# Grouped mixtures of experts: two tables of scattered rows, added afterwards, in place of scatters that add

### Which function is being tuned?

```python
probs = jax.nn.softmax(x @ router_weight, axis=-1)
top_p, top_i = jax.lax.top_k(probs, TOP_K)                  # TOP_K = 2
top_p = top_p / jnp.sum(top_p, -1, keepdims=True)
# the choices sorted by expert; at most cap = 640 are kept for each
exp_in = padded_tokens.reshape(N_EXP, cap, H)
act = jax.nn.gelu(jnp.einsum('ech,ehf->ecf', exp_in, moe_w1), approximate=False)
exp_out = jnp.einsum('ecf,efh->ech', act, moe_w2).reshape(N_EXP * cap, H)
weighted = exp_out * padded_probs[:, None]
moe = jnp.zeros((N, H)).at[padded_ids].add(weighted)
return hidden_after_attn + moe.reshape(S, B, H)
...
x = x + 0.5 * _L1_ffn_ref(_layernorm(x), ...)               # stages D and F
```

### What does the change do?

Scatters write without adding, into a `sums` table that has one part for first choices and one for second choices; both are filled with zeros first. A token's row of second-choice flags (`oh2`, 8 columns) is stored beside its gates, so a gathered row is 144 instead of 136 columns wide. Ahead of each eviction an operation on VectorE adds 2,048 to the index of a second choice. There are two semaphores for the scatters, one for even and one for odd experts, and an expert's scatters wait for those two experts earlier. At the end of both stages the two parts are loaded back and added to x on VectorE; stage F stores x to the output.

```diff
-ROW = C + E
+ROW = C + 2 * E
@@ spare rows for empty slots
-    d["spare"][:] = B * T - P + d["slot_of"]
+    d["spare"][:, 0:SB] = 2 * B * T - P + d["slot_of"]
+    d["spare"][:, SB:2 * SB] = d["spare"][:, 0:SB] + CAP
@@ buffers
+        put_row = carve(E * SB).rearrange("p (e i) -> p e i", e=E)
+        big_at[0] = 12288
+        back = [carve(NT * C).rearrange("p (t c) -> p t c", t=NT) for _ in range(2)]
-        sums_d = nc.dram_tensor("sums", (B * T + CAP, C), F32, kind="Internal").ap()
+        sums_d = nc.dram_tensor("sums", (3 * B * T + 2 * CAP, C), F32, kind="Internal").ap()
@@ SyncE's DMAs
-                sp.dma_start(of_tiles(rows_d[:, C:ROW]), gate[:]).then_inc(s_rows, 16)
-                for c in range(B):
-                    sp.wait_ge(s_half, 4 * m + c + 1)
-                    sp.dma_start(of_tiles(sums_d[T * c:T * c + T]), x[:, TB * c:TB * c + TB]).then_inc(s_m0, 16)
+                sp.dma_start(of_tiles(rows_d[:, C:C + E]), gate[:]).then_inc(s_rows, 16)
+                sp.dma_start(of_tiles(rows_d[:, C + E:ROW]), rt[:, 5]).then_inc(s_rows, 16)
+                zeros = mask_row[:, 0:C].unsqueeze(1).broadcast_to((P, NT, C))
+                for i in range(2):
+                    sp.dma_start(of_tiles(sums_d[B * T * i:B * T * i + B * T]), zeros).then_inc(s_m0, 16)
                 weights1(2)
@@
-                if s == stages[-1]:
-                    return
-                sp.wait_ge(s_sum, 16 * SB * E * (m + 1))
+                for v in s_sum:
+                    sp.wait_ge(v, 16 * SB * E // 2 * (m + 1))
+                sp.wait_ge(s_half, 8 * m + 4)
                 for c in range(B):
-                    sp.dma_start(x[:, TB * c:TB * c + TB], of_tiles(sums_d[T * c:T * c + T])).then_inc(s_back[c], 16)
+                    for i in range(2):
+                        rows = sums_d[B * T * i + T * c:B * T * i + T * c + T]
+                        sp.dma_start(back[i][:, TB * c:TB * c + TB], of_tiles(rows)).then_inc(s_back[c], 16)
@@ the output
-            if stages[-1] in "DF":
-                sp.wait_ge(s_sum, 16 * SB * E * (gqa_no[stages[-1]] + 1))
             for c in range(B):
                 if stages[-1] in "DF":
-                    src = sums_d[T * c:T * c + T].rearrange("(p t) c -> p (t c)", t=4)
-                    sp.dma_start(out[c].rearrange("(p t) c -> p (t c)", t=4), src).then_inc(s_out, 16)
-                    continue
-                if stages[-1] in "AC":
+                    sp.wait_ge(s_half, 8 * gqa_no[stages[-1]] + 4 + c + 1)
+                elif stages[-1] in "AC":
@@ GpSimd, scatter(e)
-                        pool.wait_ge(s_m0, 16 * B * (m + 1))
-                    elif k:
-                        pool.wait_ge(s_sum, 16 * SB * k)
+                        pool.wait_ge(s_m0, 32 * (m + 1))
+                    if k >= 2:
+                        pool.wait_ge(s_sum[u], 16 * SB * (k // 2))
...
                             pool.indirect_dma_start(sums_d, bass.IndirectOffsetOnAxis(put_at[:, e, i:i + 1], 0),
-                                                    ey[u][:, i], None, compute_op=ALU.add).then_inc(s_sum, 16)
+                                                    ey[u][:, i], None).then_inc(s_sum[u], 16)
@@ VectorE, place(e, h)
-                    seq(tt(put_at[:, e], tok, spare, ALU.add))
+                    seq(tt(put_row[:, e], tok, spare, ALU.add))
@@ VectorE, evict(e, h)
-                        dve.wait_ge(s_sum, 16 * SB * (k - 1))
+                        dve.wait_ge(s_sum[e % 2], 16 * SB * (k // 2))
+                    seq(V.scalar_tensor_tensor(out=put_at[:, e, b0:b0 + nb], in0=xg[k % 3][:, b0:b0 + nb, C + E + e], scalar=float(B * T),
+                                               in1=put_row[:, e, b0:b0 + nb], op0=ALU.mult, op1=ALU.add))
@@ VectorE, the end of the mixture
-                if not last_stage:
-                    for c in range(B):
-                        dve.wait_ge(s_back[c], 16 * (m + 1))
+                for c in range(B):
+                    dve.wait_ge(s_back[c], 32 * (m + 1))
+                    xs = x[:, TB * c:TB * c + TB]
+                    seq(tt(xs, xs, back[0][:, TB * c:TB * c + TB], ALU.add))
+                    tt(xs, xs, back[1][:, TB * c:TB * c + TB], ALU.add).then_inc(s_half, 1)
+                    dve.wait_ge(s_half, 8 * m + 4 + c + 1)
+                    if not last_stage:
                         stats(x, c)
```

More of the change, by code:

```diff
@@ L52 @@
 AUG = 32
-SLOT_COLS = dict(upto=128, tiles_before=128, slot_no=CAP, expert_is=E, tile_at=1, slot_of=CAP // P, spare=CAP // P)
-ROW = C + E
+SLOT_COLS = dict(upto=128, tiles_before=128, slot_no=CAP, expert_is=E, tile_at=1, slot_of=CAP // P, spare=2 * (CAP // P))
+ROW = C + 2 * E
 HALVES = ((0, 3), (3, 2))
@@ L248, in build @@
         s_fps, s_hid, s_yps, s_ye = sem("s_fps"), sem("s_hid"), sem("s_yps"), sem("s_ye")
-        s_sum = sem("s_sum")
+        s_sum = [sem("s_sum0"), sem("s_sum1")]
         s_back = [sem(f"s_back{c}") for c in range(B)]
@@ L624, in scatter @@
                             pool.indirect_dma_start(sums_d, bass.IndirectOffsetOnAxis(put_at[:, e, i:i + 1], 0),
-                                                    ey[u][:, i], None, compute_op=ALU.add).then_inc(s_sum, 16)
-                pool.wait_ge(s_rows, 16 * (B + 1) * (m + 1))
+                                                    ey[u][:, i], None).then_inc(s_sum[u], 16)
+                pool.wait_ge(s_rows, 16 * (B + 2) * (m + 1))
                 for e in range(3):
@@ L1341, in place @@
                         return
-                    mark(V.scalar_tensor_tensor(out=spare, in0=counted, scalar=float(P), in1=sc["spare"], op0=ALU.is_equal, op1=ALU.mult))
+                    mark(V.scalar_tensor_tensor(out=spare, in0=counted, scalar=float(P), in1=sc["spare"][:, SB * (e % 2):SB * (e % 2) + SB],
+                                                op0=ALU.is_equal, op1=ALU.mult))
                     seq(tt(tok, tok, counted, ALU.add))
                     mark(V.tensor_copy(take_at[:, e], tok))
-                    seq(tt(put_at[:, e], tok, spare, ALU.add))
+                    seq(tt(put_row[:, e], tok, spare, ALU.add))
                     dve.drain().then_inc(s_idx, 1)
```

### What did one profiled run look like?

The page is one execution under the profiler, slowest core; times in us unless marked ns, Lnnn a source line. Parts: engine busy times, 40 slices in busy tenths (PEclk is TensorE's granted clock), DMA queues, the critical chain, the costliest instruction groups (busy, mean ns, idle before and its releaser), DMA issues.

```text
span 1240.3 us, 15859 instructions
## 1 busy us (share of the span) xinstructions
PE 962.2 (78%) x5135; PEld 763.7 (62%) x5135; DVE 821.6 (66%) x2163; ACT 506.9 (41%) x955; POOL 309.8 (25%) x281
## 2 busy tenths in 40 slices
PE   4999999599999799999946648774595835668772
PEld 4788887366666578888843648774242823558672
DVE  6788887578888578888887755420657887655310
ACT  2777775136666457777711105331100110124330
POOL 1000000524322200000020126887100020146885
PEclk9999999679999979999988758887798967659786
DMA  5222230232323022211200105653200000135643
GB/s 145 104 85 68 85 102 1 65 106 78 103 78 86 1 87 69 85 51 51 69 1 0 34 16 122 77 64 33 72 0 1 1 1 0 34 77 83 71 61 57
DMA packets 67243, 72.01 MB, mean 58 GB/s; under 512 B 10852, under 2 KB 51208, under 8 KB 65064
## 3 DMA queue, kind: packets, MB, share of 16 engines
q1 hardware_dynamic: 53032, 60.22, 15.8%
q0 software_dynamic: 14144, 10.95, 9.1%
HBM read 55.16 MB, written 19.14 MB: 60 GB/s over the span
## 4 chain that ended last, share of the span: by engine, by line
PE 58%; DVE 16%; POOL 12%; issue 7%; ACT 3%; DMA 3%; SPq 1%; POOLq 0%; DVEq 0%; ACTq 0%
POOL sums L624 9%; PE psum_all L713 5%; PE psum_all L715 5%; PE psum_all L714 5%; PE psum_all L700 5%; PE psum_all L701 4%; PE psum_all L702 4%; PE psum_all L867 4%; PE psum_all L975 4%; POOL big L612 4%; PE psum_all L887 3%; PE psum_all L855 3%; DVE small L1224 2%; PE psum_all L673 2%; PE psum_all L684 2%
## 5 line engine op out<-in xcount | busy, mean ns | idle before, releaser
L1110 ACT ACTIVATE big<-psum_all,b1T 128x512 f32<-128x512 f32 x256 | 179.4, 701 | 84.9 <-PE psum_all L702 84.8
L641 POOL TENSOR_TENSOR rstd<-veps,mhalf 128x8 f32<-128x8 f32 x20 | 33.8, 1691 | 627.2 <-DVE veps L1231 627.2
L624 POOL DMA_INDIRECT sums<-big,put_at x80 | 125.6, 1570 | 41.6 <-issue 21.9
L1110 ACT ACTIVATE bigr<-psum_all,b1T 128x512 fp32r<-128x512 f32 x192 | 133.8, 697 | 0.0
L1481 DVE CUSTOM_DVE_ANT_0 masked<-psum_all,mask_row 128x512 bf16<-128x512 f32 (+3 forms) x256 | 113.2, 487 | 24.6 <-PE psum_all L867 24.3
L1414 DVE TENSOR_TENSOR bigr<-big,bigr 128x512 fp32r<-128x512 f32 x192 | 120.8, 684 | 0.0
L1133 ACT ACTIVATE big<-psum_all 128x512 f32<-128x512 f32 (+1 forms) x192 | 89.0, 531 | 67.4 <-PE psum_all L855 66.4
L713 PE MATMUL psum_all<-bigr,w2h 128*128 128x512 f32 x256 | 102.1, 399 | 4.8 <-DVE bigr L1417 4.8
L700 PE MATMUL psum_all<-xTh,w1h 128*128 128x512 f32 x256 | 103.2, 403 | 0.0
L701 PE MATMUL psum_all<-xTl,w1h 128*128 128x512 f32 x256 | 102.1, 399 | 0.0
L702 PE MATMUL psum_all<-xTh,w1l 128*128 128x512 f32 x256 | 102.1, 399 | 0.0
(11 more groups left out here) (238 smaller groups left out, 2065.5 us busy)
## 6 DMA issues: line engine op xcount, KB each, us to landing
big<-gates SPq DMA_DIRECT2D x16, 1024.0 KB, 4.7
w<-in_L_ffn_W_dram SPq DMA_DIRECT2D x32, 256.0 KB, 3.1
w<-in_L_ffn_moe_w_dram SPq DMA_DIRECT2D x32, 256.0 KB, 3.5
bigr<-qaug SPq DMA_DIRECT2D x16, 256.0 KB, 3.1
rows<-xn SPq DMA_DIRECT2D x8, 256.0 KB, 2.4
sums<-x SPq DMA_DIRECT2D x8, 256.0 KB, 3.4
qaug<-xTh SPq DMA_DIRECT2D x6, 256.0 KB, 3.1
kaug<-xTh SPq DMA_DIRECT2D x6, 256.0 KB, 3.0
```

Of the source, the lines that this page charges most:

```text
L624: pool.indirect_dma_start(sums_d, bass.IndirectOffsetOnAxis(put_at[:, e, i:i + 1], 0), ey[u][:, i], None, compute_op=ALU.add).then_inc(s_s ...
L1110: act_of = lambda dst: A(dst, psum[h][:], ACT.Relu, bias=bias)
```

### What were the times without the change?

| | us |
|---|---|
| median of 3 runs | 1246.05 |
| lowest to highest | 1243.46 to 1249.82 |
| profiled execution | 1242.06 |
| its span in the profile | 1240.3 |
| TensorE, matmuls (PE) busy | 962.2 |
| VectorE (DVE) busy | 821.6 |
| ScalarE (ACT) busy | 506.9 |
| GpSimd (POOL) busy | 309.8 |

### What happened to the run time?

The kernel now needs 3.6% less time.

The changed kernel takes 1201.43 us (median; 1199.92 to 1201.89) against 1245.95 us (the kernel before, now with a fourth run): a ratio of 0.9638, with a 95% interval of 0.9612 to 0.9664. It is 44.5 us faster, and the forecast was 1202 us.

A forecast was written before the change was run, and what follows sets the result against it. The prediction took each grouped mixture as bound by GpSimd, issuing scatters and gathers one after the other. Per mixture 23 + 7 + 5 - 5 - 8 = 22 us, for both 44 us, gave 1202 us, between 1188 and 1238 us.

The forecast's parts named there:

- The add: Per grouped mixture, a plain scatter costs GpSimd what a gather costs: 40 x 0.58 = 23 us less.
- The landing waits: Near each mixture's end, scatters no longer wait until the previous one has landed: twice about 3.4 us, 7 us gained.
- The earlier weights: Ahead of the first eviction, the third expert's first weights no longer queue behind the store of x: 5 us gained per mixture.
- The longer end: At each mixture's end, four more loads, eight adds and, in the last mixture, a load before the output's store: 5 us lost.
- A cap by TensorE: Per mixture, TensorE, busy 83.80 of 128 us, wants about 90 us for eight experts: 8 us given back.
- The zeroing of the tables, the second store and the small index operations: In each mixture, zeroing, the second store of routing columns and small index operations lie beside other work: no cost counted.
- The strongest counter-case: Scatters cost 1.56 us with or without the add, landing waits move to eviction buffers: about 1257 us; slower had chance 0.07.
- The prediction's other case: In the mixtures, the scatter's price stays but the landing waits go: about 1234 us; no chance of its own given.

### Why the time came out as forecast, and which terms were mis-sized

The main cause of the gain is that a scatter which does not add costs GpSimd less. GpSimd issues 65 indirect DMAs between a mixture's first scatter and its last, nearly back to back, and an adding scatter of 128 rows keeps it busy for 1568 ns, a plain one for 995 ns. With nothing but the add put back into the 80 scatters of the changed kernel, the two mixtures took 47.5 us longer, and the kernel 1249.1 us in place of 1201.4. The 47.5 us are more than the whole gain of 44.5 us.

Point by point, per mixture:

- **The add, forecast at 23 us.** 40 scatters x 0.58 us, read from the gap between a scatter and a gather. Right: with only the add put back, the time from a mixture's first scatter to its last landing grew by 23.9 us in stage D and 23.6 us in stage F, 23.7 us in the mean (108.9 against 85.0 us, and 109.1 against 85.5).
- **The landing waits, forecast at 7 us.** Mis-sized. The prediction took two pieces of 3.4 us in the chain of waits, in which a scatter waits until the expert before has landed, as pure wait. The chain of the kernel before, in stage D, shows what they hold:

```profile
844.80 1.55 POOL sums L624
846.35 0.30 issue
846.66 3.19 DMA sums<-big,put_at
849.85 0.27 issue
850.11 1.55 POOL sums L624
```

  The piece begins with the last scatter's own instruction, so its 1.55 us and the 0.30 us behind it are spent with or without a wait; the next scatter could have started at 848.51 and started at 850.11 us: 1.6 us, not 3.4. The other wait of this mixture was 1.8 us by the same reading (859.39 to 861.17), so both were 3.4 us. Put back into the changed kernel, the wait lengthened the scatter stretch by 2.9 us per mixture with plain scatters and by 4.2 us with adding ones. The row that gives GpSimd's idle time by cause had it: 4.0 us in a mixture put down to a landing of `sums`, with the usual 0.30 us before each of the two scatters in it.
- **The earlier weights, forecast at 5 us.** The prediction took the whole 5.55 us in which the third expert's first weights were loaded as gained. Mis-sized: the first scatter came 2.2 us earlier. The rounding of these weights on VectorE, ahead of the first eviction, no longer waits for their load, but for TensorE, whose first layer of the first expert must be done with the buffer that they overwrite. One line from the timeline of the kernel before:

```profile
756.05 0.43 DVE L1309 CAST w1h<-w 128x512 fp32r<-128x512 f32 x1 [6.48 <-DMA w<-in_L_ffn_moe_w_dram]
```

  and the same instruction in the changed kernel:

```profile
753.66 0.54 DVE L1312 CAST w1h<-w 128x512 fp32r<-128x512 f32 x1 [3.07 <-PE psum_all L784]
```

  The first eviction then has a wait of its own. In the changed kernel VectorE's work just ahead of it stands idle for TensorE's second layer of the first expert:

```profile
757.01 0.16 DVE L1363 SCALAR_TENSOR_TENSOR put_at<-big 128x3 uint32<-128x3 f32 x1 [0.78 <-PE psum_all L795]
```

  So TensorE sets the first scatter now, and the wait behind the one taken away was next. Issuing this load only after the four passes over x again let the rounding start 1.0 us later and cost nothing in the mixtures (267.0 against 266.6 us).
- **The longer end, forecast at 5 us.** Too small: 7.5 us (7.1 us in stage D, 8.0 us in stage F). In stage D the statistics of x begin 5.2 us after the first load back is issued in place of 2.9 us, since two loads and two adds stand ahead of them, and two adds of 0.7 us stand ahead of the statistics of each of the three later quarters. In stage F the output, which was copied straight from the table, now waits for loads and adds.
- **A cap by TensorE, forecast to give back 8 us.** It hardly acted. The prediction does not work the 8 us out; it took TensorE's 84 us of busy time in a window of 128 us, at a mean granted clock of 0.82, as about what eight experts want. That window begins 9 us ahead of the first scatter and holds 587 matmuls. From the first scatter to the last landing TensorE was busy for 76.4 us at a mean granted clock of 0.83 in the kernel before, and for 70.8 of 86 us at 0.94 in the changed one, with about 530 matmuls in either, while GpSimd's issues filled 82.7 us. With the add put back alone it was again 76.6 us at 0.83. Busy time read at a lowered clock overstated here what TensorE needs. Only the last expert of stage D shows a wait for TensorE, through its eviction; less the 0.30 us between any two issues it is 1.0 us, and in stage F the evictions cost GpSimd 0.1 us:

```profile
836.20 0.96 POOL L627 DMA_INDIRECT sums<-big,put_at  x1 [1.27 <-DVE big L1365]
```

- **The zeroing of the tables, the second store and the small index operations, forecast at nothing.** The time in front of the first scatter fell with them in it, and the first gather came 10.6 us (stage D) and 10.5 us (stage F) after the matmul that starts the slot tables, as before. One index operation of 0.16 us stands ahead of the first eviction (the line above with L1363). No run takes them out one by one.

Taken away one after the other, from the changed kernel with both the wait and the add put back, the wait gave 4.2 us per mixture and the add 23.7 us. With the 2.2 us in front and less the 7.5 us at the end that is 22.6 us; measured were 21.4 us. The 1.2 us between them is what the kernel with both put back needs more than the kernel before in the scatter stretch; its cause stays open, and it is hardly more than such stretches vary by (with the weights loaded late, 86.9 and 84.5 us in the two stages). The forecast of 22 us holds the right main term. But the waits, the weights, the end and the cap were wrong by 2.8, 2.8, 2.5 and about 8 us, and the cap took back what the other three had too much. That the forecast of 1202 us met 1201.4 us to 1 us is luck.

The strongest counter-case was that a scatter costs the same with or without the add. Putting the add back alone refutes it: 1574 ns against 995 ns. It could be rejected with some confidence beforehand, since a gather of as many rows, also through an index list, showed the lower price. The prediction's other case, waits gone and the price kept, was put at 1234 us; the kernel with just that, the add put back alone, took 1249.1 us.

The Trainium skill's page "DMA: Bandwidth & Descriptors", section "SWDGE vs HWDGE vs iDMA", says that descriptors of a DMA issued from GpSimd are computed by software on GpSimd's cores; the time that GpSimd is busy in each scatter fits that. The same page's section "Anatomy of one DMA — SWDGE (gpsimd) path" calls descriptor generation "small, variable". Here the instruction that holds it is not short: at 0.97 to 1.57 us for 128 rows these issues fill the scatter stretch of both mixtures, and the measurement decides. Why the adding scatters waited for each other is told by that page's "Rules for kernel authors": an accumulate reads its destination and writes it later, and what lands in between is lost. No run here shows this, since none let two adds meet on a row.

### What carries over to other kernels?

Where GpSimd's issue of indirect DMAs fills a stretch, compare the busy time of one adding scatter with one plain gather of as many rows: the difference times the count is what separate, plain-written tables can save, less the loads and adds at the end. When a wait is to be taken away, read the gap between the two instructions less the work that remains in it, and look for the wait behind it. Don't cap a gain by an engine's busy time that was read at a lowered clock or over a longer window.

### What did the runs show of the hardware that was not expected?

The add also multiplies the DMA packets that a scatter is moved in. The software queue in stage D's scatter stretch, first of the changed kernel (packets, MB, share of 16 engines):

```profile
q0 software_dynamic: 2080, 4.47, 30.9%
```

and then with the add put back:

```profile
q0 software_dynamic: 6560, 4.47, 46.5%
```

For the same bytes, 40 adding scatters make 4,480 packets more, 112 each. Over the whole program the queue has 5,184 packets plain and 14,144 in the kernel before. The 15 gathers ahead of the first scatter have 480 packets, 32 each, and each of the two stores of gates, in other stages, has 32. With these, 32 for a plain scatter and 144 for an adding one, all four counts come out (25 x 32 + 40 x 32 = 2,080; 25 x 32 + 40 x 144 = 6,560; 160 x 32 + 64 = 5,184; 80 x 176 + 64 = 14,144). Whether the packets are why GpSimd needs 0.57 us longer was not tried apart and is not shown.
